# Layer-norm statistics of the next tile issued one tile ahead, and the Q product moved to one PSUM bank

### What does this kernel compute?

```python
xn = layernorm(x)                                   # over 1024 features
# attention without softmax
Q = sigmoid(xn @ W_Q); K = sigmoid(xn @ W_K); V = xn @ W_V
KV = einsum('bnhk,bnhv->bhkv', K, V)                # summed over all 4096 tokens
out = (Q @ KV) / (Q @ K.sum(1) + 1e-8) @ W_fc
s = layernorm(out + xn) * gamma + beta
# mixture of experts: sigmoid router, 4 of 32 experts by groups, and 2 shared halves
g = silu(moe(xn))
return x + s * g
```

### Which lines change?

The load of x, its cast, its square and the two sums (`emit_front`) and the statistics after them (`emit_stats`) become two functions. The first two tiles' loads, and the front and the statistics of tile 0, run ahead of the loop. In iteration t the front of tile t+1 is emitted first, then the broadcast and the normalisation of tile t, and the statistics of tile t+1 are emitted after the routing of tile t. The load of tile t+2 is emitted right after the first normalisation instruction of tile t. The sums and the broadcast use bank 3 in even and bank 7 in odd tiles; so the Q product, which used 4 and 7 in turn, uses bank 4 alone.

```diff
+    def emit_front(tt_):
+        par_ = tt_ % 2
+        sbk = 3 if par_ == 0 else 7
+        pv = P(lambda e_, par_=par_: e_.tensor_copy(xbA[:], xA[par_][:]),
+               (d_x[par_], ldx_pre[tt_]), (s_v, A_v2.get(tt_ - 1, 0)),
+               (s_pe, A_g12.get(tt_ - 1, (0, 0))[1]))
+        A_xa[par_][0] = pv
         v2 = V(lambda e_: e_.tensor_tensor(x2A[:], xbA[:], xbA[:], ALU.mult), (s_p, pv))
+        A_v2[tt_] = v2
+        g1 = M([mm(bank[sbk][0:1, 0:256], sbk, onesb[:], xbA[:, c, :], c == 0, c == 7)
+                for c in range(8)], (s_p, pv), (s_v, A_vf[par_]))
+        g2 = M([mm(bank[sbk][0:1, 256:512], sbk, onesb[:], x2A[:, c, :], c == 0, c == 7)
                 for c in range(8)], (s_v, v2))
+        A_g12[tt_] = (g1, g2)
+
+    def emit_stats(tt_, gb_prev_ms):
+        par_ = tt_ % 2
+        sbk = 3 if par_ == 0 else 7
+        V(lambda e_, sbk=sbk: e_.tensor_single_scalar(slA[0], bank[sbk][0:1, 0:256],
+                                                      1.0 / D, ALU.mult),
+          (s_pe, max(A_g12[tt_][1], gb_prev_ms)))
...
         sv = S(lambda e_: e_.activation(slA[2], slA[1], AF.Sqrt), (s_v, vv))
         V(lambda e_: e_.reciprocal(slA[3], slA[2]), (s_s, sv))
...
+        A_vb[tt_] = vb
+
+    emit_ldx(0)
+    emit_ldx(1)
+    emit_front(0)
+    emit_stats(0, 0)
+
+    for t in range(NT):
+        par = t % 2
+        sbk = 3 if par == 0 else 7
+        if t + 1 < NT:
+            emit_front(t + 1)
+
+        ga = M([mm(bank[sbk][:, 0:256], sbk, onesr[:], slA[3], True, True)], (s_v, A_vb[t]))
+        gb = M([mm(bank[sbk][:, 256:512], sbk, onesr[:], slA[1], True, True)])
...
+        if t + 2 < NT:
+            emit_ldx(t + 2)
         vf = V(lambda e_, bb3=bb3: e_.tensor_tensor(xnfA[:], xn1A[:], bb3, ALU.add))
...
         for oc in range(8):
-            qbk = 4 if oc % 2 == 0 else 7
-            w4 = [(s_v, A_b4v)] if qbk == 4 else []
-            gq = M([mm(bank[qbk][:, 0:256], qbk, wqv[:, ic, oc * 128:(oc + 1) * 128],
+            w4 = [(s_v, A_b4v)] if oc == 0 else []
+            gq = M([mm(bank[4][:, 0:256], 4, wqv[:, ic, oc * 128:(oc + 1) * 128],
                        xnbA[:, ic, :], ic == 0, ic == 7) for ic in range(8)],
-                   (s_p, pc), (d_wi, gw_init), (s_s, q_cons[qbk]), *w4)
+                   (s_p, pc), (d_wi, gw_init), (s_s, q_cons[4]), *w4)
...
+            sq = S(lambda e_, oc=oc: e_.activation(qstA[:, oc, :], bank[4][:, 0:256],
+                                                   AF.Sigmoid), (s_pe, gq), *extra)
+            q_cons[4] = sq
...
+        if t + 1 < NT:
+            emit_stats(t + 1, gb)
```

More of the change, by code:

```diff
@@ L277, in build_core @@
     kv_banks = [(0, 0), (0, 1), (0, 2), (1, 0), (1, 1), (1, 2), (2, 0), (2, 1)]
-    q_cons = {4: 0, 7: 0}
+    q_cons = {4: 0}
     A_xa = [[0, 0], [0, 0]]
-    A_v2 = 0
-    A_g2 = 0
-    A_vf = 0
+    A_v2 = {}
+    A_g12 = {}
+    A_vf = [0, 0]
+    A_vb = {0: 0}
     A_pc = 0
@@ L297, in emit_ldx @@
             d_x[tt_ % 2], (s_p, A_xa[tt_ % 2][0]), (s_v, A_xa[tt_ % 2][1]))
[L299 to L307, removed]
+    def emit_front(tt_):
[5 more added lines that the diff above has]
+        A_xa[par_][0] = pv
         v2 = V(lambda e_: e_.tensor_tensor(x2A[:], xbA[:], xbA[:], ALU.mult), (s_p, pv))
[L309 to L312, removed]
+        A_v2[tt_] = v2
+        g1 = M([mm(bank[sbk][0:1, 0:256], sbk, onesb[:], xbA[:, c, :], c == 0, c == 7)
+                for c in range(8)], (s_p, pv), (s_v, A_vf[par_]))
+        g2 = M([mm(bank[sbk][0:1, 256:512], sbk, onesb[:], x2A[:, c, :], c == 0, c == 7)
                 for c in range(8)], (s_v, v2))
[L314 to L317, removed]
+        A_g12[tt_] = (g1, g2)
[5 more added lines that the diff above has]
+          (s_pe, max(A_g12[tt_][1], gb_prev_ms)))
+        V(lambda e_, sbk=sbk: e_.tensor_single_scalar(slA[1], bank[sbk][0:1, 256:512],
+                                                      1.0 / D, ALU.mult))
         V(lambda e_: e_.tensor_tensor(slA[2], slA[0], slA[0], ALU.mult))
@@ L322, in build_core @@
         V(lambda e_: e_.reciprocal(slA[3], slA[2]), (s_s, sv))
[L323 to L328, removed]
+        vb = V(lambda e_: e_.scalar_tensor_tensor(slA[1], slA[0], -1.0, slA[3],
+                                                  ALU.mult, ALU.mult))
+        A_vb[tt_] = vb
[10 more added lines that the diff above has]
+        gb = M([mm(bank[sbk][:, 256:512], sbk, onesr[:], slA[1], True, True)])
+        ab3 = bank[sbk][:, 0:256].unsqueeze(1).to_broadcast([128, 8, 256])
+        bb3 = bank[sbk][:, 256:512].unsqueeze(1).to_broadcast([128, 8, 256])
+        xn1m = V(lambda e_, par=par, ab3=ab3: e_.tensor_tensor(xn1A[:], xA[par][:], ab3,
+                                                               ALU.mult),
                  (s_pe, gb), (s_p, A_pc))
         A_xa[par][1] = xn1m
+        if t + 2 < NT:
+            emit_ldx(t + 2)
         vf = V(lambda e_, bb3=bb3: e_.tensor_tensor(xnfA[:], xn1A[:], bb3, ALU.add))
-        A_vf = vf
+        A_vf[par] = vf
         pc = P(lambda e_: e_.tensor_copy(xnbA[:], xnfA[:]), (s_v, vf), (d_st, d_st.n),
@@ L335, in build_core @@
         A_pc = pc
-        A_xa[par][0] = pv
         vl = V(lambda e_: e_.tensor_tensor(xnlA[:], xnfA[:], xnbA[:], ALU.subtract), (s_p, pc))
@@ L343, in build_core @@
         for oc in range(8):
-            qbk = 4 if oc % 2 == 0 else 7
-            w4 = [(s_v, A_b4v)] if qbk == 4 else []
-            gq = M([mm(bank[qbk][:, 0:256], qbk, wqv[:, ic, oc * 128:(oc + 1) * 128],
+            w4 = [(s_v, A_b4v)] if oc == 0 else []
+            gq = M([mm(bank[4][:, 0:256], 4, wqv[:, ic, oc * 128:(oc + 1) * 128],
                        xnbA[:, ic, :], ic == 0, ic == 7) for ic in range(8)],
-                   (s_p, pc), (d_wi, gw_init), (s_s, q_cons[qbk]), *w4)
+                   (s_p, pc), (d_wi, gw_init), (s_s, q_cons[4]), *w4)
             extra = [(d_st, d_st.n)] if oc == 0 else []
-            sq = S(lambda e_, oc=oc, qbk=qbk: e_.activation(qstA[:, oc, :], bank[qbk][:, 0:256],
-                                                            AF.Sigmoid), (s_pe, gq), *extra)
-            q_cons[qbk] = sq
+            sq = S(lambda e_, oc=oc: e_.activation(qstA[:, oc, :], bank[4][:, 0:256],
+                                                   AF.Sigmoid), (s_pe, gq), *extra)
+            q_cons[4] = sq
         DT(lambda e_, t=t: e_.dma_start(
@@ L412, in build_core @@
             V(lambda e_, sfc3=sfc3: e_.tensor_reduce(m1A, sfc3, AX.X, ALU.max))
-            V(lambda e_, sfc3=sfc3, m1b=m1b, t03=t03: e_.tensor_tensor(t03, sfc3, m1b, ALU.is_equal))
+            V(lambda e_, sfc3=sfc3, m1b=m1b, t03=t03: e_.tensor_tensor(t03, sfc3, m1b,
+                                                                       ALU.is_equal))
             V(lambda e_, t03=t03: e_.tensor_single_scalar(t0A, t0A, NEG, ALU.mult))
@@ L432, in build_core @@
             for j in range(4):
-                src = cA[j % 2]
+                src_ = cA[j % 2]
                 dst = cA[(j + 1) % 2]
-                V(lambda e_, src=src: e_.reduce_max(mx8A[:, 0:1], src, AX.X))
+                V(lambda e_, src_=src_: e_.reduce_max(mx8A[:, 0:1], src_, AX.X))
                 if j < 3:
-                    V(lambda e_, src=src, dst=dst: e_.match_replace(dst, mx8A, src, NEG))
+                    V(lambda e_, src_=src_, dst=dst: e_.match_replace(dst, mx8A, src_, NEG))
             V(lambda e_: e_.tensor_copy(t4A, mx8A[:, 0:1]))
@@ L443, in build_core @@
                 sh = 1 << k2
-                src = pf[k2 % 2]
+                src_ = pf[k2 % 2]
                 dst = pf[(k2 + 1) % 2]
-                V(lambda e_, src=src, dst=dst, sh=sh: e_.tensor_copy(dst[:, 0:sh], src[:, 0:sh]))
-                V(lambda e_, src=src, dst=dst, sh=sh: e_.tensor_tensor(
-                    dst[:, sh:NE], src[:, sh:NE], src[:, 0:NE - sh], ALU.add))
+                V(lambda e_, src_=src_, dst=dst, sh=sh: e_.tensor_copy(dst[:, 0:sh],
+                                                                       src_[:, 0:sh]))
+                V(lambda e_, src_=src_, dst=dst, sh=sh: e_.tensor_tensor(
+                    dst[:, sh:NE], src_[:, sh:NE], src_[:, 0:NE - sh], ALU.add))
             pfin = pf[1]
@@ L464, in build_core @@
             V(lambda e_, t=t, sti=sti: e_.tensor_copy(w_all[:, 2 * t + sti, :], wtA))
+        if t + 1 < NT:
+            emit_stats(t + 1, gb)
     b7bf = bank[7][:].bitcast(BF16)
     vwe = 0
-    gq7 = q_cons[7]
     pw_all = s_v.n
@@ L471, in build_core @@
         gtr = M([lambda e_, sub=sub: e_.transpose(b7bf[0:32, 0:128], w_all[:, sub, :], id_s[:])],
-                (s_v, max(pw_all, vwe)), (s_s, gq7))
+                (s_v, max(pw_all, vwe)))
         vwe = V(lambda e_, sub=sub: e_.tensor_copy(wemA, b7bf[0:32, 0:128]),
```

### What did one profiled run look like?

How to read it: one execution, slowest core, us unless ns; L and a number is a source line. 1 busy time by engine, 2 the same in 40 slices (tenths; PEclk the granted TensorE clock), 3 DMA queues, 4 the chain that set the end, 5 groups by cost and what they waited for, 6 DMA issues and landing times.

```text
span 9550.1 us, 106733 instructions; the slowest of 8 cores (9525.1 to 9550.1 us)
## 1 busy us (share of the span) xinstructions
PE 6849.5 (72%) x30841; PEld 2966.3 (31%) x31397; DVE 2540.2 (27%) x5302; ACT 2141.6 (22%) x3592; POOL 3219.1 (34%) x2769
## 2 busy tenths in 40 slices
PE   3343428888888358888886388888883588888863
PEld 2222213333333123333332133333331233333321
DVE  3444431111111431111112511111114311111125
ACT  1111102222222012222222022222220122222220
POOL 0000004444444014444442034444440144444430
PEclk7666669999999579999998599999996799999985
DMA  3010123444444124444443134344441144433421
GB/s 69 22 29 25 29 41 61 72 72 72 64 67 69 44 53 64 67 72 72 69 65 61 39 63 72 63 67 72 72 69 44 39 72 72 72 64 66 72 38 33
DMA packets 476813, 560.98 MB, mean 59 GB/s; under 512 B 13399, under 2 KB 390234, under 8 KB 476250
## 3 DMA queue, kind: packets, MB, share of 16 engines
q0 software_dynamic: 369088, 469.80, 30.9%
q1 hardware_dynamic: 107162, 84.33, 3.0%
HBM read 956.48 MB, written 33.82 MB: 104 GB/s over the span
## 4 chain that ended last, share of the span: by engine, by line
PE 53%; DVE 16%; POOL 15%; issue 7%; ACT 4%; DMA 3%; DVEq 1%; ACTq 0%; POOLq 0%; SPq 0%
PE bank L244 53%; POOL mixed L585 14%; ACT scr_f L577 3%; DVE scr_bf L632 2%; DVE scr_bf L557 2%; DVE scr_bf L561 1%; DVEq L37 1%; DMA scr_bf<-q_scr 1%; DVE scr_bf L637 1%; DVE scr_bf L635 1%; DMA xn_scr<-scr_bf 1%; DVE scr_bf L685 1%; DVE scr_bf L629 1%; DMA w_scr<-scr_bf 0%; DMA xq_bf<-xn_scr 0%
## 5 line engine op out<-in xcount | busy, mean ns | idle before, releaser
L244 PE MATMUL bank<-xq_bf,wbuf 128*128 128x512 bf16 x17052 | 3788.0, 379 | 147.5 <-DMA xq_bf<-xn_scr 85.3
L585 POOL TENSOR_TENSOR mixed<-scr_f,mixed 128x512 f32<-128x512 f32 x2112 | 2672.3, 1265 | 3505.9 <-ACT scr_f L577 3236.2
L244 PE MATMUL bank<-scr_bf,wbuf 128*128 128x512 bf16 (+1 forms) x9560 | 2283.5, 373 | 1016.9 <-DVE scr_bf L561 418.1
L244 PEld LDWEIGHTS bank<-xq_bf,wbuf 128*128 128x128 bf16 x17408 | 1704.8, 98 | 2188.8 <-issue 140.2
L557 DVE TENSOR_TENSOR scr_bf<-bank,scr_bf 128x512 bf16<-128x512 f32 x1024 | 708.3, 692 | 5154.5 <-PE bank L244 5075.7
L577 ACT ACTIVATE scr_f<-bank 128x512 f32<-128x512 f32 x2176 | 1299.6, 597 | 2388.7 <-POOL mixed L585 1272.1
L244 PEld LDWEIGHTS bank<-scr_bf,wbuf 128*128 128x128 bf16 x9728 | 832.4, 98 | 2475.0 <-issue 1860.1
L548 ACT ACTIVATE scr_bf<-bank 128x512 bf16<-128x512 f32 x1088 | 649.9, 597 | 2409.2 <-PE bank L244 2335.0
L244 PE MATMUL bank<-scr_bf,e_s 2*128 2x256 f32 x256 | 151.9, 695 | 538.2 <-DVE scr_bf L632 538.2
L561 DVE TENSOR_TENSOR scr_bf<-scr_bf 128x512 bf16<-128x512 bf16 x1024 | 435.9, 426 | 108.8 <-DVE scr_bf L557 3.2
L655 POOL CAST scr_bf<-scr_f 128x2048 bf16<-128x2048 f32 x16 | 30.3, 1892 | 1175.1 <-DVE scr_f L652 1175.1
(11 more groups left out here) (127 smaller groups left out, 2252.8 us busy)
## 6 DMA issues: line engine op xcount, KB each, us to landing
wbuf<-gw_all POOLq DMA_DIRECT2D x136, 1024.0 KB, 11.5
wbuf<-uw_all POOLq DMA_DIRECT2D x136, 1024.0 KB, 16.9
wbuf<-dw_all POOLq DMA_DIRECT2D x136, 1024.0 KB, 21.1
scr_f<-x_fm SPq DMA_DIRECT2D x32, 1024.0 KB, 7.6
scr_bf<-w_scr POOLq DMA_DIRECT2D x128, 256.0 KB, 20.9
out_fm<-scr_f SPq DMA_DIRECT2D x16, 1024.0 KB, 5.0
xn_scr<-scr_bf SPq DMA_DIRECT2D x16, 512.0 KB, 2.9
q_scr<-scr_bf SPq DMA_DIRECT2D x16, 512.0 KB, 4.0
```

The costliest lines, as they stand in the source:

```text
L244: return lambda e_, o=bk_ap, l=lhsT, r=rhs, st=first, sp=last: e_.matmul(o, l, r, start=st, stop=sp, skip_group_check=True)
L585: ph = P(lambda e_, hc=hc, tt=tt: e_.tensor_tensor(mixed[:, hc, tt * 512:(tt + 1) * 512], evB[hc % 2], mixed[:, hc, tt * 512:(tt + 1) * 51 ...
```

### What were the times without the change?

| what | value |
|---|---|
| measured runs | 9547.0 and 9971.58 us |
| profiled execution: its time | 9551.84 us |
| profiled execution: its span, slowest core | 9550.1 us |
| mean granted TensorE clock, all cores | 0.889 to 0.890 |
| TensorE busy, whole span | 6849.5 us (72%) |
| granted clock from 500 to 1000 us (stage A) | 0.66 |
| TensorE / VectorE busy from 500 to 1000 us | 196.95 / 244.47 us |
| load of x (1024 KB), issue to landing, median | 7.6 us |
| store to xn_scr (512 KB), issue to landing, median | 2.9 us |

### What was expected?

The prediction took a serial chain of short steps in each of stage A's sixteen tiles as the bound. Its terms summed as 9547 + 92 + 43 + 16 - 3 = 9695 us, 8 in 10 between 9610 and 9780 us.

### What happened to the run time?

The kernel now needs 1.2% more time.

| | before | after |
|---|---|---|
| median of all executions | 10029.89 us (10) | 9893.74 us (11) |
| undisturbed executions | 9547.0 to 9568.26 us | 9676.09 to 9689.59 us |
| ratio of these, 95% interval | | 1.0125 [1.0107, 1.0142] |
| profiled execution, span of the slowest core | 9550.1 us | 9688.0 us |

What follows compares the result with a forecast made beforehand.

Steps and rivals of the forecast that it cites:

- The gaps: Q product, stage A: with bank 4 alone each of seven groups waits 0.82 us for the eviction before it, +92 us.
- The clock: Q product, stage A: idle time keeps some three groups a tile at the slower clock, 2.7 us a tile, +43 us.
- worst case, all groups slow: Q product, stage A: every group stays at the slower clock, giving some 9770 us for the launch.
- The same durations in series in another order: Statistics chain, stage A: moved statistics hardly shorten it; only one handoff of about 0.2 us goes, -3 us over the launch.
- The earlier load of x overlaps the store: Stage A: the load overlaps the xn_scr store the first Q eviction waits for, 1 us a tile, +16 us.

### Why was the prediction right in kind and a little high?

**The main cause.** The kernel got 1.25% [1.07, 1.42] slower, about 119 us, because the Q product has one PSUM bank in place of two. Each group of eight matmuls must wait until ScalarE has evicted the group before it, and the time from the first to the last Q eviction of a tile grew from 7.21 to 14.74 us, 120 us over sixteen tiles. With these Q lines alone put into the kernel before, and no look-ahead, stage B started 118.9 us later, an execution took 9671.51 us, beside 9568.6 us, and the undisturbed cores of all its executions took 114 us more in the mean. With two Q banks put back into the changed kernel and all of the look-ahead kept, stage B started 5.6 us later than before and the kernel took 9555 to 9575 us, beside 9567 to 9574 us.

**The gaps, "0.82 us for each of seven groups, +92 us": right in the sum, in part by luck.** The forecast added 0.2 us to ScalarE, 0.38 for the eviction and 0.24 back. The two handoffs took 0.15 us each, so TensorE idles only 0.68 us between two groups; but a group that stands alone takes 1.03 us at the upper clock, where it took 0.9 in the block of 48. The two misses cancel: a group and its gap take 1.71 us, seven of them 11.97; before, the same stretch took 6.33 us in tiles whose clock was up throughout. That is 5.6 us a tile, 90 us over sixteen. The Trainium skill (page "PSUM — Partial Sum Buffer", section "Summary: rules for kernel authors") says to target a different bank, or at least a different quadrant, where PSUM is read while a matmul runs; the trace shows the price of the one bank, 0.68 us of idle time a group, and none within the blocks of 48 matmuls for two.

**The clock, "some three groups a tile stay slow, +43": right in kind, over-sized.** The mean stretch from first to last eviction after is 14.74 us, 2.8 above the 11.97, and a group at the lower level costs 1.87 - 1.03 = 0.84 us more: a little over three of the seven groups a tile. But the kernel before lost 0.9 us a tile in the same way (7.21 against 6.33), and the forecast didn't take that off. What is left is 1.9 us a tile, 30 us. On such losses the Trainium skill (page "TensorE: Matmul & The Clock Gate", section "A second HAM failure mode: psum-queue depth-cycling") says that in a kernel which cycles through PSUM banks short idle times between matmul groups make the clock go back and forth between its levels. The trace agrees in part: with gaps of 0.68 us the first groups of a product take 1.87 us at a granted clock of 0.50, but the clock then rises once and does not fall again within the product. The forecast's worst case, all groups slow, was some 9770 us; the kernel before with one bank and one wait more in front of each group, where that happened in all tiles but the first, took 9772.94 us.

**"The same durations in series in another order, -3": right in kind, too small.** The forecast said that the moved statistics leave the chain of waits as long as it was, less one handoff a tile. From the square-root stage to the first Q eviction a tile after the first takes 2.9 us more, from the last Q eviction to the next square root 3.5 us less: 0.65 us gained in each of fifteen tiles, 10 us. The look-ahead of a tile gains hardly anything because each engine keeps program order: the next tile's square and sums stand in the queues ahead of this tile's broadcast, so they stay between routing and broadcast. With two banks and the same front moved behind the router product, square and sums were off the chain, stage B started 54 to 62 us earlier than before, and the undisturbed cores took 9465 to 9505 us, beside 9527 to 9572. A gain of this size was there, and the front's place in the queues forfeited it.

**"The earlier load of x overlaps the store, +16": wrong.** The forecast allowed 1 us a tile for a store of xn that the load would slow down. Nothing of it came. In the tiles of the slowest core the load lands 0.4 to 1.5 us after the store is issued, so the two hardly overlap, and the store's pieces in the chain of waits averaged 3.41 us before and 3.39 after over the sixteen tiles.

**Left out: the first tile, +13.** The forecast put nothing down for it. The first broadcast now stands behind sums that need the second tile's x, which lands at 66 us amid the weight loads: the first normalisation starts at 73.85 us, where it was 60.59.

**The sum.** Forecast: 92 + 43 + 16 - 3 = +148, 9695 us, a ratio of 1.0155. By the traces: 90 + 30 + 0 - 10 + 13 = +123, and 2 us more behind the last tile, against 125.5 measured at the start of stage B. The step that failed is the size of two terms, the store's 16 us that were 0 and the clock's 43 that were 30; the first tile, put at nothing, took back 13 us of these 29. The undisturbed times, 9676 to 9690 us, lie nearer to the forecast of 9695 us than its terms deserve: they were added to 9547 us, the shortest of the kernel before's undisturbed times, whose mean is 9560 us. What separates the 125.5 us in stage A from about 119 in the launch lies within the spread of the ratio; its cause stays open.

### What carries over to other kernels?

Before a PSUM bank is taken from a product to make room for a look-ahead, price the loss: groups times the idle time behind the eviction, and on top of that the clock which TensorE doesn't get back between the gaps; here this alone was 119 us for a look-ahead that could bring some 54 to 63. A look-ahead is worth what it takes out of the queues ahead of the next needed instruction: emit the next tile's work where each engine waits anyhow, not in front of this tile's critical step. And look at the first round by itself, where data for two rounds must now land before the first can proceed.

### What did the runs show of the hardware that was not expected?

One wait more in front of each group lengthened TensorE's gap by only 0.11 us, from 0.68 to 0.79 us, and the granted clock then stayed at its lower level: in the kernel before with one Q bank and that wait on all eight groups, every later tile kept groups of 1.87 us to the end (first to last Q eviction 18.6 us), and the 32 K and V matmuls behind them took 7.2 to 10.2 us rather than 7.07; in the first tile of the same execution, which lacks the wait, and in every tile of the kernel with the wait on the first group alone, the groups went from 1.87 to 1.03 us within the product (first to last eviction 13.3 to 16.5 us). The undisturbed executions of the two kernels took 9772.94 and 9671.51 us. So a wait that is long satisfied is not free, and here a tenth of a microsecond more between groups went with some 4 us a tile in the Q product and 100 us in the launch.
